# Two expert layers: results scattered by token, and the first two tiles collected by products with a slot table

### What is the reference?

```python
x = x + L0_xattn(layernorm(x), ctx, ctx, mask)     # 32 x 32 tokens of 256, 16 heads, 257 context rows
x = x + L0_attn(layernorm(x))
x = x + L0_ffn(layernorm(x))
x = x + L1_xattn(layernorm(x), ctx)                # rms norm of q and k per head, rotary
x = x + L1_attn(layernorm(x))
x = x + L1_ffn(layernorm(x))

def _L0_ffn_ref(x, router_w, w1, b1, w2, b2):      # 8 experts, hidden 1024, the best 2 of each token
    router_probs = softmax(x_flat @ router_w.T)
    top_k_probs, top_k_idx = jax.lax.top_k(router_probs, TOP_K)
    top_k_probs = top_k_probs / (top_k_probs.sum(axis=-1, keepdims=True) + 1e-08)
    for e in range(E):
        h = new_gelu(x_flat @ w1[e].T + b1[e])
        out_e = h @ w2[e].T + b2[e]
        output = output + cw[:, e:e + 1] * out_e    # cw: the gates, zero for experts not chosen

def _L1_ffn_ref(x, w_gate, w1, w3, w2):            # 8 experts, hidden 512, the best 2 of each token
    top_logits, sel = jax.lax.top_k(xt @ w_gate, TOP_K)
    probs = softmax(top_logits)
    h = silu(xt @ w1[e]) * (xt @ w3[e])
    out = sum over k of probs[:, k] * (h @ w2[e])[sel[:, k]]
```

### Which lines change?

Four things are changed. (1) After its output is copied from PSUM, each tile is scattered by GpSimd to a DRAM tensor in token order; each scattered token row carries two more columns, its number and its first expert, from which VectorE derives the destination row of every slot (`places`; unused slots go to a spare row). Each of these scatters waits for the one before it. The 16 gathers become four plain reads of 512 KB on the sync engine's queue. (2) The first two tiles are not read back from DRAM: VectorE compares the slot of each token with the numbers 0 to 255, and TensorE multiplies the tokens by that table (`collect`), which gives the two tiles transposed. The weights of three tiles, not two, are loaded ahead of the scatters' end, and the fourth's after the token reads. (3) In the first expert layer ScalarE, not VectorE, copies the transposed gates, and the eight products for the output bias go to eight different halves of PSUM banks. (4) Around cross attention, the additions of the results to x come before the norms of the first keys instead of after them, and the step that joins and projects a group's output is one slot later in the rotation, with a second buffer.

The core of the diff (of the parts left out, the loads of the constants come in two pieces, the tokens' wide rows replace the normalized ones in the transposes of layers 2 and 5, and counts of semaphores follow):

```diff
@@ -50,7 +50,14 @@
 C_FIRST = C_OWN + QB * NKEY
-NCONST = C_FIRST + 1
+C_TOKEN = C_FIRST + 1
+C_PLACE = C_TOKEN + NT
+EARLY_TILES = 2
+SLOTS = EARLY_TILES * P
+NCONST = C_PLACE + SLOTS
+ROW = D + 2
 HG = 3
...
@@ -66,6 +73,8 @@
     c[:, C_EVEN:C_EVEN + 2] = (p[:, None] // HD % 2 == np.arange(2)[None])
+    c[:, C_TOKEN:C_TOKEN + NT] = p[:, None] + P * np.arange(NT)[None] + 1
+    c[:, C_PLACE:C_PLACE + SLOTS] = np.arange(SLOTS)[None]
     same = (p[:, None] // HD == np.arange(8)[None])
...
@@ -260,8 +269,9 @@
-        both = ar.take(KC, 2, P)
-        joined, second = ar.take(KC, P), ar.take(KC, P)
+        both = [ar.take(KC, 2, P) for _ in range(2)]
+        joined, second = [v.rearrange("p (c q) -> p c q", c=KC) for v in (lraw, lsq)]
         prob = [ar.take(4, S) for _ in range(2)]
...
@@ -283,7 +293,7 @@
-        OUT_SLOT = 2
+        OUT_SLOT = 3
...
@@ -343,13 +353,21 @@
         eb1 = [ar.take(H0 // P) for _ in range(EB)]
-        eh = [ar.take(H0 // P, P) for _ in range(2)]
+        eh2 = ar.take(2, H0 // P, P)
+        eh = [eh2[:, k, :, :] for k in range(2)]
+        goes = eh2.rearrange("p k c q -> p (k c q)").rearrange("p (t s) -> p t s", t=NT)
         esilu = [ar.take(H1) for _ in range(2)]
-        exs = [ar.take(D) for _ in range(EB)]
-        exT = [ar.take(KC, P) for _ in range(2)]
+        exs = [ar.take(ROW) for _ in range(EB)]
+        exT2 = ar.take(2, KC, P)
+        exT = [exT2[:, k, :, :] for k in range(2)]
         eys = [ar.take(D) for _ in range(2)]
-        eyg = [[ar.take(D) for _ in range(TOPK)] for _ in range(NT)]
-        zero = sb("zero", [P, D])
+        eyg = ar.take(NT, TOPK, D)
+        xrow = eyg.rearrange("p t i d -> p (t i d)")[:, 0:NT * ROW].rearrange("p (t w) -> p t w", w=ROW)
+        zero = sb("zero", [P, ROW])
+        unlike = sb("unlike", [P, 1])
+        dest = [sb(f"dest{k}", [P, 1], U32) for k in range(EB)]
         onehot = [sb(f"onehot{i}", [P, NT, E_]) for i in range(TOPK)]
...
@@ -362,8 +380,9 @@
         tile_expert = sb("tile_expert", [P, NTILE], I32)
-        xslot = [nc.dram_tensor(f"xslot{l}", [NTILE * P, D], F32, kind="Internal").ap() for l in range(2)]
-        yslot = [nc.dram_tensor(f"yslot{l}", [NTILE * P, D], F32, kind="Internal").ap() for l in range(2)]
+        xslot = [nc.dram_tensor(f"xslot{l}", [NTILE * P, ROW], F32, kind="Internal").ap() for l in range(2)]
+        ytok = [nc.dram_tensor(f"ytok{l}", [TOPK * (TOK + 1), D], F32, kind="Internal").ap() for l in range(2)]
         rw0 = sb("rw0", [P, KC, E_])
...
@@ -434,48 +455,59 @@
-                def store(m, k):
-                    sp.wait_ge(q["dnc"], base + m + 1)
-                    sp.dma_start(yslot[l][bass.ds(m * P, P), :], eys[k % 2]).then_inc(q[f"ys{k % 2}"], 16)
                 sp.wait_ge(routed, ROUTED[l]["tiles"])
...
                 weights(1, 1)
+                weights(2, 2)
                 sp.wait_ge(scattered, 16 * TOPK * NT * (l + 1))
-                for k in range(EB):
+                for k in (2, 3, 0, 1):
                     tokens(k, k)
-                for k in range(2, EB):
-                    weights(k, k)
-                def turn_over(m, k, more):
-                    if more:
-                        sp.wait_ge(q["xst"], base + m + 1)
-                        tokens(m + EB, k)
-                        sp.wait_ge(q["dnw"], base + m + 1)
-                        weights(m + EB, k)
-                    store(m, k)
+                weights(3, 3)
+                def turn_over(m, k):
+                    sp.wait_ge(q["xst"], base + m + 1)
+                    sp.wait_ge(q["dest"], base + m + 1)
+                    tokens(m + EB, k)
+                    sp.wait_ge(q["dnw"], base + m + 1)
+                    weights(m + EB, k)
...
                     for k in range(EB):
-                        turn_over(EB * it + k, k, True)
-                for m in range((ROUNDS - 2) * EB, NTILE):
-                    turn_over(m, m % EB, m + EB < NTILE)
+                        turn_over(EB * it + k, k)
+                for m in range((ROUNDS - 2) * EB, NTILE - EB):
+                    turn_over(m, m % EB)
+            def expert_results(l):
+                for k in range(2):
+                    sp.wait_ge(ms[f"ys{k}"], 16 * (l + 1) * ((NTILE + 1 - k) // 2))
+                for h in range(2):
+                    for i in range(TOPK):
+                        first = i * (TOK + 1) + 1 + h * TOK // 2
+                        sp.dma_start(eyg[:, h * NT // 2:h * NT // 2 + NT // 2, i, :],
+                                     ytok[l][first:first + TOK // 2, :].rearrange("(t p) d -> p t d", p=P)).then_inc(gathered[h], 16)
...
             sp.dma_start(rw1[:, :, :], io["rw1"].rearrange("(c p) n -> p c n", p=P)).then_inc(weights_in, 16)
+            sp.dma_start(const[:, C_PLACE:], io["const"][:, C_PLACE:]).then_inc(weights_in, 16)
             sp.wait_ge(blank, 1)
...
                 sp.dma_start(xslot[l].rearrange("(t p) d -> p t d", p=P),
-                             zero[:, :].unsqueeze(1).to_broadcast([P, NTILE, D])).then_inc(zeroed, 16)
+                             zero[:, :].unsqueeze(1).to_broadcast([P, NTILE, ROW])).then_inc(zeroed, 16)
             expert_traffic(0)
...
             expert_traffic(1)
+            expert_results(1)
             sp.wait_ge(x_ready, 6)
...
             sp.wait_ge(out_stored, 16)
+        def biases(t):
+            return bank[(7, 4, 5, 6)[t // 2]][:, D * (t % 2):D * (t % 2) + D]
...
@@ -989,10 +1021,19 @@
                     for t in range(NT):
-                        after(pe, q["cwbc"], t - 1)
-                        mm(bank[4 + t % 2][:, 0:D], gateT[:, t * P:t * P + P], b2sb[:, :], start=True, stop=True)\
-                            .then_inc(q["cwb"], 1)
-                    pe.wait_ge(q["cwbc"], NT)
+                        if t == 6:
+                            pe.wait_ge(routed, ROUTED[l]["slots"])
+                        mm(biases(t), gateT[:, t * P:t * P + P], b2sb[:, :], start=True, stop=True).then_inc(q["cwb"], 1)
+                def collect():
+                    for t in range(NT):
+                        pe.wait_ge(q["goes"], l * NT + t + 1)
+                        for c in range(KC):
+                            ins = mm(bank[3 * c][:, 0:SLOTS], xrow[:, t, c * P:c * P + P], goes[:, t, :],
+                                     start=(t == 0), stop=(t == NT - 1))
+                            if t == NT - 1:
+                                ins.then_inc(q["xst"], 1)
...
@@ -1003,7 +1044,7 @@
-                    pe.wait_ge(q["xsc"], base + m + 1)
+                    pe.wait_ge(q["xsc"], base + (EARLY_TILES if isinstance(m, int) and m < EARLY_TILES else m + 1))
                     pe.wait_ge(q[f"w{k}"], (32 if l == 0 else 16) * (2 * l * OF[k] + it + 1))
...
@@ -1019,6 +1060,8 @@
                 def lower(m, k):
+                    if l == 0 and isinstance(m, int) and m == 0:
+                        pe.wait_ge(q["cwbc"], 4)
                     pe.wait_ge(q["upc"], 2 * base + (2 if l == 0 else 1) * (m + 1))
...
@@ -1036,9 +1079,8 @@
-                turn(0, 0, 0)
+                collect()
                 hidden(0, 0, 0)
-                turn(1, 1, 0)
                 tiles(pe, body)
...
@@ -1338,6 +1380,9 @@
                     A(lg[:, :, :], lg[:, :, :], ACT.Exp).then_inc(gate_exp, 1)
+                    act.wait_ge(ranked, RANKED[l]["gates"])
+                    for b in range(2):
+                        A(gateT[:, 512 * b:512 * b + 512], bank[4 + b][0:E_, :], ACT.Copy).then_inc(q["cwtc"], 1)
                 else:
...
@@ -1402,6 +1447,8 @@
                         to, of = xpad[:, t, :, 0:HD], of.rearrange("p (h d) -> p h d", d=HD)
+                    elif s in (2, 5):
+                        to = xrow[:, t, 0:D]
                     V.tensor_scalar(to, of, ln_mv[:, t, 0:1], ln_rs[:, t:t + 1], ALU.subtract, ALU.mult).then_inc(ln_norm, 1)
...
@@ -1457,23 +1504,23 @@
                     if j == 0:
-                        after(dve, q["joined"], n)
-                    V.tensor_tensor(both[:, :, :, T * j:T * j + T],
+                        after(dve, q["joined"], n - 1)
+                    V.tensor_tensor(both[k][:, :, :, T * j:T * j + T],
                                     bank[5][:, 0:P].rearrange("p (c e q) -> p c e q", c=KC, e=2),
...
-                def join(n):
+                def join(n, k):
...
                         V.scalar_tensor_tensor(second[:, c, :].rearrange("p (j q) -> p j q", j=QB),
-                                               both[:, c, 1, :].rearrange("p (j q) -> p j q", j=QB), const[:, C_EVEN + 1:C_EVEN + 2],
+                                               both[k][:, c, 1, :].rearrange("p (j q) -> p j q", j=QB), const[:, C_EVEN + 1:C_EVEN + 2],
                                                vlast[l][:, c, bass.ds(n * QB, QB)].unsqueeze(2).to_broadcast([P, QB, T]),
...
                     dve.wait_ge(q["half"], KC * n + KC)
```

(86 more changed lines are left out.)

### What did one profiled run look like?

One profiled execution on the slowest core, in us unless ns is written; L12 is line 12 of the kernel. 1 busy time (PEld: TensorE's weight loads), 2 busy tenths in 40 slices (PEclk: granted clock), 3 DMA queues, 4 the chain that ended last, 5 costly groups with the idle time before them and its releaser, 6 DMA issues.

```text
span 1134.0 us, 23933 instructions
## 1 busy us (share of the span) xinstructions
PE 915.2 (81%) x8634; PEld 740.7 (65%) x8634; DVE 515.2 (45%) x1472; ACT 465.5 (41%) x1372; POOL 324.7 (29%) x374
## 2 busy tenths in 40 slices
PE   5899999979886299999961788999986860799980
PEld 3677777744564199999941566777754650799970
DVE  3656656530564201111138598777765662122222
ACT  2676776633232033333221566777765640111100
POOL 2211112001100500000074467787862424000004
PEclk9999999989897599999975899999999885899995
DMA  8111116000000688888341101111000004699943
GB/s 249 68 40 39 39 52 237 2 1 0 1 1 1 241 311 324 325 321 328 141 153 37 38 3 38 39 40 37 0 1 2 2 1 171 231 337 334 335 163 106
DMA packets 50561, 135.75 MB, mean 120 GB/s; under 512 B 16168, under 2 KB 37552, under 8 KB 44464
## 3 DMA queue, kind: packets, MB, share of 16 engines
q1 hardware_dynamic: 47408, 126.28, 31.2%
q0 software_dynamic: 3072, 8.39, 2.2%
HBM read 117.35 MB, written 17.30 MB: 119 GB/s over the span
## 4 chain that ended last, share of the span: by engine, by line
PE 67%; DVE 17%; issue 5%; POOL 3%; ACT 2%; SPq 2%; DMA 1%; another core or an unknown queue 1%; DVEq 0%; POOLq 0%; ACTq 0%
PE lower L1017 15%; PE upper L1026 11%; PE upper L592 8%; PE upper L621 7%; PE upper L657 5%; PE lower L643 3%; PE upper L674 3%; POOL xslot L2029 3%; PE upper L799 2%; DVE x L1864 2%; PE upper L694 1%; PE lower L535 1%; PE upper L603 1%; PE upper L678 1%; PE lower L844 1%
## 5 line engine op out<-in xcount | busy, mean ns | idle before, releaser
L1017 PEld LDWEIGHTS lower<-arena 128*128 128x128 f32 x1472 | 175.0, 195 | 6.0 <-DVE arena L1830 3.8
L1017 PE MATMUL lower<-arena 128*128 128x128 f32 x1472 | 175.9, 279 | 2.5 <-DVE arena L1830 2.5
L1026 PE MATMUL upper<-arena 128*128 128x256 f32 x552 | 126.4, 379 | 0.0
L2035 POOL DMA_INDIRECT arena<-yslot,slot x32 | 30.5, 953 | 323.0 <-DMA yslot<-arena 313.9
L621 PE MATMUL upper<-wkv,arena 128*128 128x256 f32 x512 | 121.8, 380 | 0.0
L1026 PEld LDWEIGHTS upper<-arena 128*128 128x128 f32 x552 | 101.5, 190 | 12.0
L621 PEld LDWEIGHTS upper<-wkv,arena 128*128 128x128 f32 x512 | 94.5, 191 | 11.5
L1352 ACT ACTIVATE arena<-lower,arena 128x128 f32<-128x128 f32 x184 | 52.4, 369 | 106.1 <-PE lower L1017 106.1
L657 PE MATMUL upper<-const,arena 128*128 128x128 f32 x512 | 80.1, 279 | 6.8 <-ACT arena L1160 6.2
L592 PE MATMUL upper<-wkv,arena 128*128 128x256 f32 x256 | 75.4, 429 | 10.8 <-DVE arena L1618 4.5
L657 PEld LDWEIGHTS upper<-const,arena 128*128 128x128 f32 x512 | 59.8, 143 | 28.6 <-issue 12.5
(11 more groups left out here) (236 smaller groups left out, 1647.4 us busy)
## 6 DMA issues: line engine op xcount, KB each, us to landing
arena<-in_ew_dram SPq DMA_DIRECT2D x23, 2048.0 KB, 7.2
arena<-in_ew_dram SPq DMA_DIRECT2D x23, 1536.0 KB, 6.1
arena<-in_ctxT_dram SPq DMA_DIRECT2D x16, 1028.0 KB, 5.1
xslot<-zero SPq DMA_DIRECT2D x2, 2944.0 KB, 15.3
arena<-xslot SPq DMA_DIRECT2D x46, 128.0 KB, 5.8
yslot<-arena SPq DMA_DIRECT2D x46, 128.0 KB, 6.1
const<-in_const_dram SPq DMA_DIRECT2D x1, 1152.0 KB, 7.6
x<-in_x_dram SPq DMA_DIRECT2D x1, 1024.0 KB, 5.7
```

What stands on the lines that cost most here:

```text
L1017: ins = mm(bank[1 + half][:, i * P:i * P + P], ew[k][:, at:at + P], exT[k % 2][:, c, :], start=(c == 0), stop=(c == KC - 1))
L1026: ins = mm(bank[4 + k % 2][:, 0:D], eh[k % 2][:, i, :], ew[k][:, at:at + D], start=(i == 0), stop=(i == nh - 1))
```

### What were the times without the change?

| what | value |
|---|---|
| three runs | 1139.77, 1146.0, 1145.46 us; median 1145.46 us |
| profiled execution | 1135.93 us, its span 1134.0 us |
| mean granted TensorE clock | 0.907 |
| PE busy | 915.2 us (81%) |
| DVE, ACT, POOL busy | 515.2, 465.5, 324.7 us |
| PE L1026 (products of 256 columns), x552 | 126.4 us |
| PE L1017 (products of 128 columns), x1472 | 175.9 us |
| POOL L2029, scatter, x32 | 31.0 us, idle before 89.0 us |
| POOL L2035, gather, x32 | 30.5 us, idle before 323.0 us |

### Faster or slower?

The kernel now needs 2.8% less time.

| | before | after |
|---|---|---|
| runs | 1138.53 to 1146.0 us, four | 1103.93 to 1113.77 us, four |
| median | 1142.62 us | 1111.61 us |
| ratio after / before | | 0.972, 95% interval 0.9683 to 0.9757 |
| profiled execution, span | 1135.93, 1134.0 us | 1113.55, 1111.7 us |
| mean granted TensorE clock | 0.907 | 0.918 |

What follows compares the result with a forecast made beforehand. TensorE was taken to run expert tiles without gaps, so gains lie at the stages' edges: 8 + 10 + 10 + 10 - 1 = 37 us, from 1145.5 to 1108 us, range 1092 to 1126.

Steps and rivals of the forecast that it cites:

- start of the first expert stage: Wait of 15.23 us before the first turn; eight bias products and three weight loads limit the gain to 8 us.
- start of the second: First expert product at about 960 instead of 970.58 us; the third tile still needs the scatter, so about 10 us saved.
- handover to cross attention: After the first expert stage, additions to x start from about 580 instead of 601.90 us; 10 us counted as gain.
- end of the kernel: After the last store, one tile's scatter (about 3 us) and four reads (about 8 us) replace the gathers: 10 us gained.
- costs, all in the second stage: Two small VectorE passes and a waited-for scatter (about 4 us against 5.5) per tile, two more columns per row: 1 us.
- the way that I had named as the strongest to a slower kernel: Chained scatters over 6 us each pace 23 tiles, adding 2 us each in the second stage: 1160 us; slower 0.04.

### Why the forecast direction and size held, and which terms were wrong

The forecast was 1108 us with a range of 1092 to 1126; measured 1111.61 us. The forecast came from five terms, of which the two traces show:

| term | forecast | measured |
|---|---|---|
| start of the first expert stage | 8 | 4.2 |
| start of the second | 10 | 7.9 |
| handover to cross attention | 10 | 18.7 |
| end of the kernel | 10 | 6.6 |
| costs, all in the second stage | -1 | -6.8 |
| ahead of the first slots | none | -8.3 |
| sum | 37 | 22.3 |

That the total came within 4 us of the forecast is partly luck: misses of both signs cancelled, and 9 of the 31 us between the medians are not in the traces, which lie 22.3 us apart.

**Main cause of the outcome.** Two parts of the change carry it: the expert results reach the tokens without GpSimd's 16 gathers and are added to x ahead of the next layer's keys, and the first two tiles of each expert stage come from a slot table instead of a read behind the scatters. With the results' path and VectorE's order at the handover both put back, and the collection kept, the kernel stood at 0.9894 of the kernel before; the full change is at 0.972. So the results' path and the order give 1.7% (20 us of the 32 that the ratio 0.972 makes of 1142 us; the intervals leave 6 us either way), and what stays, above all the collection of the first two tiles by products with a slot table, 1.1% (12 us). Undone alone, the collection costs more than that: 1.9% or 21 us, of which the traces show 19.7 at the starts of the two expert stages. The rest of the change takes some of this back, by slower scatters and by the time lost ahead of the first slots.

**The handover (forecast 10 us, measured 18.7).** The step was right in kind: additions to x can start earlier when results come by ordered reads. The additions start 21.7 us sooner after the last copy; the forecast took half of that back for the keys' work that now comes behind them. It was undersized because it did not see what delayed that work. In the kernel before, ScalarE's copies of the keys stood still for 3.20 and 4.50 us while GpSimd issued its 16 gathers or just after, and VectorE waited for them (8.44 us). Behind this wait VectorE's instructions on the keys took about 1.0 us each while GpSimd ran the work that the gathers had delayed, and 0.29 us when that was over:

```profile
585.76 0.38 ACT L1097 ACTIVATE arena<-upper 128x256 f32<-128x256 f32 x1 [3.20 <-remote]
...
590.64 0.38 ACT L1097 ACTIVATE arena<-upper 128x256 f32<-128x256 f32 x1 [4.50 <-remote]
...
592.38 5.08 POOL L1931 TENSOR_TENSOR arena<-arena 128x512 f32<-128x512 f32 x5
...
595.54 1.03 DVE L1541 SCALAR_TENSOR_TENSOR root_t<-root_v,root_y 128x128 f32<-128x128 f32 x1
```

With reads in place of the gathers, and the keys still first, both delays were gone: VectorE waited at most 1.2 us between the keys' sums, and the same instructions took 0.29 us from the start. From the last tile's copy to the next layer's slots the kernel before took 378.3 us; with collection only, 376.6; with the additions first but gathers kept, 367.1; with ordered reads but the keys first, 362.9; with both, 359.7. Against the kernel with collection only, the additions first give 9.5 us, the ordered reads 13.7 and both 16.9: each way around the gathers does more than half of it alone, as the additions no longer wait for the keys, or the keys no longer suffer from the gathers.

**The start of the second stage (forecast 10, measured 7.9).** The table and its 32 products were sized rightly: 8.66 us for the products, between the 7 and 15 us of the forecast, and the first expert product 10.1 us after the first scatter's issue instead of 24.8. The forecast capped the gain at 10 us because the third tile still needs the scatter. The cap was another: the third tile's turn waited for nothing, while TensorE waited 6.62 us for VectorE's product of the first tile, which started only at 954.10 us, 2.38 us after the end of GpSimd's last scatter issue; TensorE then ran 16 products at half clock (3.78 us, granted clock 0.50). With the collection undone this stretch grew by 9.5 us.

**The start of the first stage (forecast 8, measured 4.2).** The step that failed: the forecast took the landing of the scatters and the weights' place in the queue as the only limits. The scatters did get slower, 26.4 us instead of 21.6, and the third weight load is the reason: with it issued behind the token reads they landed in 22.2 us. The time stayed all the same, at 32.4 us from slots to the third tile, since ScalarE's first Gelu started 2.2 us after the end of GpSimd's last scatter issue in either case, some 6 us after the first half of its products were ready, and TensorE's clock fell to its lower level, 1.2 GHz, while it waited (granted clock 1.00 from 389 to 399 us, 0.50 from 404 to 409 us). The page "DMA: Bandwidth & Descriptors" of the Trainium skill, in its section on queues, rings and completion order, says that a DMA engine takes turns between the queues it has work for; that scatters last longer beside more weight loads, 22.2 against 26.4 us, fits this, though no run shows the turns themselves.

**The costs (forecast 1 us, measured 6.8 in the second stage).** Each tile's result scatter waits for the one before; the forecast set one at 4 us against a tile's 5.5, so that the chain would hide. In the second stage they took 5.0 us in the median from issue to landing (6.5 in the first), beside weight loads that kept the DMA engines 81% busy. With the issue of the next, a step of the chain was more than a tile: from the first scatter's issue (962.16 us) to the nineteenth's (1074.90) it took 6.3 us in the mean. The stage grew from 119.4 to 126.2 us; with the chain taken away it was 119.7. This is the way that I had named as the strongest to a slower kernel: it costs 0.3 us a tile, not the feared 2, and none in the first stage, whose tiles take 7.2 us. The Trainium skill's "Perfetto Trace Analysis" says, in its sections on DMA instructions (HWDGE and SWDGE), that the descriptor which raises the semaphore waits until the write before it is confirmed, and in the HWDGE one that this can take surprisingly long when the target is HBM. The trace agrees that the landing is the long part, 0.96 us of GpSimd against 5.8 us in the median of all 46 scatters until landed; how much of it is this wait, no run here shows.

**The end (forecast 10, measured 6.6).** The reads were as forecast (5.4 us to the first half). The term that was missing is the chain: the last two scatters were issued at 1085.71 and 1089.56 us, though the last products ended at 1082.9. With the chain taken away the end was 9.6 us shorter than before the change, as forecast.

**What stays open.** Nine of the 31 us between the medians lie outside the two traces. All seven traced kernels with the change's other parts reach the second layer's normalization at 241.9 to 244.1 us, the one trace of the kernel before at 240.3, and the first slots at 373.4 to 379.4 against 371.1 us. Some 3 us of the changed kernel's 8.3 lie in the first router's products, which ran at half the clock (6.99 us, granted clock 0.50, against 3.95 at 0.92). Whether the projection's later slot in the first cross attention costs the other part was not tried. The single parts whose ratios overlap the full change's (the keys first again, the chain taken away, the third tile's weights late) are told apart by stretches of one trace each, not by the times.

### What carries over to other kernels?

An engine's burst of indirect DMAs costs more than its own time: look at what the other engines do during it and at the work of its own that it delays, and move either the burst or their work. When a stage's start is shortened, look in the trace for what TensorE waits for next, since that caps the gain, and do not take it from the path of the data alone (here it was one ScalarE or VectorE instruction that started behind GpSimd's burst, not the third tile's tokens). A chain of small dependent DMAs has to be priced at its landing time under load plus its issue, 5.0 and 1 us here in the second stage, not at the landing time beside little traffic (2.4 us for the last token scatter of the second stage before the change, with the DMA engines 30% busy ahead of it).

### What was unexpected of the hardware?

In GpSimd's bursts of 16 indirect DMAs some instructions of ScalarE and VectorE waited although their producers had long been done, and most started at a constant distance from the burst's end. In the first expert stage ScalarE's first Gelu started 2.17, 2.25, 2.19, 2.24, 2.20 and 2.20 us after the end of the last scatter's issue, in six kernels (the changed one, and with the gathers put back, the keys first again, the chain taken away, both parts of the handover back, the third weights late), though the token reads behind the scatters' landing began between 1.6 and 7.4 us after it. These starts are as constant counted from ScalarE's own last instruction (24.8 to 24.9 us of idle time), so this stage alone does not tie them to the burst. In the second stage VectorE's first product started 2.38, 2.35, 2.37, 2.31 and 2.28 us after it in five of them, while its idle time before varied from 11.2 to 12.8 us; with both parts put back it started 1.4 us before the burst's end. The profile gives another core or an unknown queue as the releaser. Not all work is held: VectorE's copies and additions ran at 394 to 398 us in the middle of a burst, and so did the second stage's first Silu at 945.5 us. What is held, and by what, was not found; the loads of instructions in the trace end at other times (the nearest in the changed kernel starts at 406.94 us, the Gelu at 403.27).

VectorE's instructions were slowed by GpSimd in another way too. Beside GpSimd's `tensor_tensor` work of 128x512 its instructions on 128x128 elements took about 1.0 us instead of 0.23 to 0.29, and 0.29 again as soon as that work had ended, before the change as well as with both parts of the handover put back. With the gathers alone put back, two additions to x took 1.98 us beside that work and 0.99 us without it.
